# The cross-attention stage ahead of a six-layer transformer: inputs in quarters, three batches in flight, norm per batch, tables on GpSimd

### What does this kernel compute?

```python
# x, ctx: (8, 256, 128); six layers, 16 heads of 64, window 32
def xattn(x, w1, v1, w2):                  # all three are ctx, one set per batch
    h1 = einsum('eth,efh->etf', x, w1)
    h2 = einsum('eth,efh->etf', x, v1)     # equal to h1 here
    return einsum('etf,efh->eth', gelu(h1) * h2, w2)

x = x + tanh(g_xattn[0]) * xattn(layernorm(x), ctx, ctx, ctx)
t = layernorm(x)
for i in range(6):
    t = attn_layer(shift_tokens(t), Wqkv[i], q_scale[i], k_scale[i], Wo[i]) + t
    t = ffn_layer(shift_tokens(t), ln_g[i], ln_b[i], W1[i], b1[i], W2[i], b2[i]) + t
x = x + tanh(g_ffn[0]) * t
# attn_layer: q, k l2-normalized, times scale, rotary with per-position tables
# (cos, sin, a decay), then attention in windows of 32 that also see the one before
```

### Which lines change?

The input x comes in four quarters on SyncE's queue, the context in four quarters on ScalarE's queue, followed there by the first layer's QKV weights; the six scales of a kind come in one transfer. The identity and the gates have semaphores of their own. The copies of the context are dropped. TensorE's order holds three batches in flight. The second norm is made batch by batch, its powers on GpSimd too, and the rotary tables are made by GpSimd, those of layers 1 to 5 after the last power.

```diff
--- before.py
+++ after.py
@@ tiles
+        cosc = sb("cosc", [P, TILES * 2 * DH])
+        sinc = sb("sinc", [P, TILES * 2 * DH])
...
@@ SyncE
-            sp.dma_start(X1[:, :, :], x_v).then_inc(x_in, 16)
-            sp.dma_start(CTX, ctx_v).then_inc(ctx_in, 16)
-            for l in range(DEPTH):
-                sp.dma_start(QS[:, l, 0:DH], wide(q_scale[l:l + 1, :], 0, P)).then_inc(scale_in, 16)
-                sp.dma_start(QS[:, l, DH:2 * DH], wide(k_scale[l:l + 1, :], 0, P)).then_inc(scale_in, 16)
-            sp.dma_start(ident[:, :], c_ident).then_inc(const_in, 16)
+            for i in range(4):
+                sp.dma_start(X1[:, quarter(i), :], x_v[:, quarter(i), :]).then_inc(x_in[i], 16)
+            sp.dma_start(ident[:, :], c_ident).then_inc(ident_in, 16)
+            sp.dma_start(gates[:, 0:1], wide(g_xattn.rearrange("(a n) -> a n", a=1), 0, P)).then_inc(gates_in, 16)
+            sp.dma_start(gates[:, 1:2], wide(g_ffn.rearrange("(a n) -> a n", a=1), 0, P)).then_inc(gates_in, 16)
+            sp.dma_start(QS[:, :, 0:DH], wide(q_scale.rearrange("(a l) d -> a l d", a=1), 0, P)).then_inc(scale_in, 16)
+            sp.dma_start(QS[:, :, DH:2 * DH], wide(k_scale.rearrange("(a l) d -> a l d", a=1), 0, P)
+                         ).then_inc(scale_in, 16)
+            sp.dma_start(cosc[:, :], c_cos).then_inc(const_in, 16)
+            sp.dma_start(sinc[:, :], c_sin).then_inc(const_in, 16)
+            sp.dma_start(mask[:, :, :].rearrange("p t n -> p (t n)"), c_mask).then_inc(const_in, 16)
...
-                for third in range(3):
-                    load_qkv(l, third)
+                if l:
+                    for third in range(3):
+                        load_qkv(l, third)
...
@@ TensorE (the old `first`, shown above, is removed)
+            def turn_in(b):
+                if not 0 <= b < NB:
+                    return
+                pe.wait_ge(f_xn, b + 1)
+                if b % 2 == 0:
+                    pe.wait_ge(ctx_in[b // 2], 16)
+                after(pe, f_ev, b - 1)
+                for t in range(TILES):
+                    tr(TQ[b % 2][:, t * P:(t + 1) * P], Y[:, b * TILES + t, :], ident[:, :])
+                    last = tr(TQ[b % 2][:, SEQ + t * P:SEQ + (t + 1) * P], CTX[:, b * TILES + t, :], ident[:, :])
+                last.then_inc(f_tr, 1)
+
+            def hidden(b):
+                if not 0 <= b < NB:
+                    return
+                pe.wait_ge(f_ev, b + 1)
+                after(pe, f_u, b - 1)
+                for f in range(TILES):
+                    last = mm(FP[b % 2][:, f * SEQ:(f + 1) * SEQ], XCT[b % 2][:, SEQ + f * P:SEQ + (f + 1) * P],
+                              XCT[b % 2][:, 0:SEQ], start=True, stop=True)
+                last.then_inc(f_h, 1)
+
+            def mixed(b):
+                if not 0 <= b < NB:
+                    return
+                pe.wait_ge(f_u, b + 1)
+                after(pe, f_x1, b - 1)
+                for t in range(TILES):
                     for f in range(TILES):
+                        last = mm(KB[b % 2][:, t * D:(t + 1) * D],
+                                  Us[b % 2][:, f * SEQ + t * P:f * SEQ + (t + 1) * P], CTX[:, b * TILES + f, :],
+                                  start=(f == 0), stop=(f == TILES - 1))
+                last.then_inc(f_o, 1)
+
+            pe.wait_ge(ident_in, 16)
+            for b in range(NB + 3):
+                turn_in(b)
+                hidden(b - 1)
+                mixed(b - 3)
+
+            pe.wait_ge(const_in, 16 * 5)
...
@@ ScalarE (the old `first` is removed)
-            act.wait_ge(const_in, 16 * 8)
+            for i in range(4):
+                act.dma_start(CTX[:, quarter(i), :], ctx_v[:, quarter(i), :]).then_inc(ctx_in[i], 16)
+            for third in range(3):
+                cols = slice(third * INNER, (third + 1) * INNER)
+                act.dma_start(Wqkv[:, 0, cols], wqkv[0, :, cols]).then_inc(wqkv_in, 16)
+            act.wait_ge(gates_in, 16 * 2)
             f(tg[:, :], gates[:, :], ACT.Tanh).then_inc(tanh_done, 1)
+
+            def evac_in(b):
+                if not 0 <= b < NB:
+                    return
+                act.wait_ge(f_tr, b + 1)
+                after(act, f_h, b - 1)
+                f(XCT[b % 2], TQ[b % 2][:, :], ACT.Copy).then_inc(f_ev, 1)
+
+            def gelu_in(b):
+                if not 0 <= b < NB:
+                    return
+                act.wait_ge(f_h, b + 1)
+                after(act, f_u, b - 1)
+                f(Gs[b % 2], FP[b % 2], ACT.Gelu).then_inc(f_gelu, 1)
+
+            for b in range(NB + 1):
+                evac_in(b)
+                gelu_in(b - 1)
+            act.wait_ge(const_in, 16 * 5)
             f(maskb[:, :, :], mask[:, :, :], ACT.Copy).then_inc(bf_done, 1)
             f(identb[:, :], ident[:, :], ACT.Copy).then_inc(bf_done, 1)
...
@@ VectorE (the old `means`, `first`, table loop and last norm are removed)
+            def batch_stats(b):
+                for i in range(b * TILES, (b + 1) * TILES):
                     last = dve.bn_stats(BSa[:, i, :], X1[:, i, :])
                 last.then_inc(f_stats, 1)
+            def batch_means(b):
+                for i in range(b * TILES, (b + 1) * TILES):
                     last = dve.bn_aggr(MVa[:, i, :], BSa[:, i, :])
                 last.then_inc(f_mv, 1)
+            def normalize(b, done):
+                for i in range(b * TILES, (b + 1) * TILES):
+                    last = ts(Y[:, i, :], X1[:, i, :], MVa[:, i, 0:1], RVa[:, i:i + 1], ALU.subtract, ALU.mult)
+                last.then_inc(done, 1)
+
+            def quarter_stats(i):
+                dve.wait_ge(x_in[i], 16)
+                batch_stats(2 * i)
+                batch_stats(2 * i + 1)
+                dve.wait_ge(f_stats, 2 * i + 2)
+                batch_means(2 * i)
+                batch_means(2 * i + 1)
+
+            def quarter_in(i):
+                dve.wait_ge(f_rv, i + 1)
+                normalize(2 * i, f_xn)
+                normalize(2 * i + 1, f_xn)
+
+            quarter_stats(0)
+            for i in range(4):
+                if i < 3:
+                    quarter_stats(i + 1)
+                quarter_in(i)
+
+            def product(b):
+                if not 0 <= b < NB:
+                    return
+                dve.wait_ge(f_gelu, b + 1)
+                after(dve, f_o, b - 1)
+                tt(Us[b % 2], FP[b % 2], Gs[b % 2], ALU.mult).then_inc(f_u, 1)
+
+            def residual(b):
+                if not 0 <= b < NB:
+                    return
+                dve.wait_ge(f_o, b + 1)
+                stt(out=X1[:, batch(b), :], in0=KB[b % 2][:, 0:TILES * D].rearrange("p (t d) -> p t d", t=TILES),
+                    scalar=tg[:, 0:1], in1=X1[:, batch(b), :], op0=ALU.mult, op1=ALU.add).then_inc(f_x1, 1)
+                dve.wait_ge(f_x1, b + 1)
+                batch_stats(b)
+                dve.wait_ge(f_stats, NB + b + 1)
+                batch_means(b)
+
+            def normed(b):
+                if not 0 <= b < NB:
+                    return
+                dve.wait_ge(f_rv, 4 + b + 1)
+                normalize(b, y_ready)
+
             dve.wait_ge(tanh_done, 1)
+            for b in range(NB + 3):
+                product(b)
+                residual(b - 2)
+                normed(b - 3)
...
+                if i == 0 and n % NB == 0:
+                    dve.wait_ge(tab_done, layer(n) + 1)
...
@@ GpSimd
+            def inverse_in(i):
+                pool.wait_ge(f_mv, 2 * i + 2)
+                power(RVa[:, quarter(i)], MVa[:, quarter(i), 1], f_eps, i, f_rv)
+
+            def inverse_x1(b):
+                pool.wait_ge(f_mv, NB + b + 1)
+                power(RVa[:, batch(b)], MVa[:, batch(b), 1], f_eps, 4 + b, f_rv)
+
+            def tables(l):
+                qs = QS[:, l, :].rearrange("p (c s d) -> p c s d", c=2, s=2)
+                for t in range(TILES):
+                    cols = slice(t * 2 * DH, (t + 1) * 2 * DH)
+                    tt(TA[:, l, cols], cosc[:, cols], QS[:, l, :], ALU.mult)
+                    last = tt(TB[:, l, cols].rearrange("p (c s d) -> p c s d", c=2, s=2),
+                              sinc[:, cols].rearrange("p (c s d) -> p c s d", c=2, s=2),
+                              qs[:, :, ::-1, :], ALU.mult)
+                last.then_inc(tab_done, 1)
+
+            for i in range(4):
+                inverse_in(i)
             for i in range(2):
                 last = pool.memset(BAND[i][:, :, :], 0.0)
             last.then_inc(zeroed, 1)
-            for k in range(2):
-                pool.wait_ge(f_mv, k + 1)
-                power(RVa[:, :], MVa[:, :, 1], f_eps, k, f_rv)
+            pool.wait_ge(scale_in, 16 * 2)
+            pool.wait_ge(const_in, 16 * 5)
+            tables(0)
+            for b in range(NB):
+                inverse_x1(b)
+            for l in range(1, DEPTH):
+                tables(l)
```

(45 more changed lines are left out.)

### What does the profiler show before the change?

How to read it: one execution, slowest core, us unless ns; L and a number is a source line. 1 busy time by engine, 2 the same in 40 slices (tenths; PEclk the granted TensorE clock), 3 DMA queues, 4 the chain that set the end, 5 groups by cost and what they waited for, 6 DMA issues and landing times.

```text
span 1650.2 us, 51636 instructions
## 1 busy us (share of the span) xinstructions
PE 1546.2 (94%) x21440; PEld 1108.4 (67%) x21440; DVE 1357.2 (82%) x2253; ACT 1118.3 (68%) x1947; POOL 1138.4 (69%) x1115
## 2 busy tenths in 40 slices
PE   2679999999999999999999999999999999999985
PEld 2336677777767667776776776777677677777764
DVE  3688898888888889888988888888898888888862
ACT  2256776776777677677767767777776776777762
POOL 1268677768767767776776777677677667777750
PEclk9899999999999999999999999999999999999998
DMA  6001111112112111211211121121122111112111
GB/s 201 0 16 35 26 36 39 26 34 54 39 39 59 42 26 37 64 39 38 59 30 26 49 65 39 41 47 26 38 59 55 38 34 42 26 28 48 26 31 45
DMA packets 53216, 70.36 MB, mean 43 GB/s; under 512 B 14836, under 2 KB 25848, under 8 KB 52984
## 3 DMA queue, kind: packets, MB, share of 16 engines
q1 hardware_dynamic: 52984, 67.05, 16.4%
HBM read 18.77 MB, written 1.05 MB: 12 GB/s over the span
## 4 chain that ended last, share of the span: by engine, by line
PE 90%; issue 3%; DVE 3%; ACT 1%; POOL 1%; SPq 1%; DMA 0%; POOLq 0%; DVEq 0%; ACTq 0%
PE KB L430 30%; PE TQ L446 11%; PE M L502 10%; PE SP L463 8%; PE M L536 7%; PE TQ L487 7%; PE TQ L489 6%; PE M L550 4%; PE SP L456 3%; PE M L521 1%; POOL T L1015 1%; PE M L407 1%; PE SP L335 1%; PE M L512 1%; PE M L513 0%
## 5 line engine op out<-in xcount | busy, mean ns | idle before, releaser
L1004 POOL TENSOR_TENSOR T<-T 128x512 f32<-128x512 f32 x384 | 481.3, 1274 | 204.1 <-DVE T L853 204.0
L430 PE MATMUL KB<-Wqkv,YT 128*128 128x512 f32 x1152 | 568.8, 603 | 14.6 <-DVE T L853 7.8
L1015 POOL TENSOR_TENSOR T<-T,RN 128x512 f32<-128x512 f32 x384 | 388.4, 1043 | 18.0 <-DVE RN L824 18.0
L850 DVE TENSOR_TENSOR T<-KB,TA 128x512 f32<-128x512 f32 x384 | 262.0, 682 | 116.7 <-ACT SQ L704 110.2
L704 ACT ACTIVATE SQ<-KB 128x512 f32<-128x512 f32 x384 | 229.0, 596 | 147.6 <-PE KB L430 145.7
L430 PEld LDWEIGHTS KB<-Wqkv,YT 128*128 128x128 f32 x1152 | 196.6, 191 | 137.2 <-issue 84.8
L990 POOL TENSOR_TENSOR PB<-PB,RS 128x1024 f32<-128x1024 f32 x96 | 182.7, 1903 | 134.0 <-DVE RS L907 134.0
L853 DVE TENSOR_TENSOR T<-KB,TB 128x512 f32<-128x512 f32 x384 | 260.9, 679 | 0.0
L864 DVE TENSOR_REDUCE SSQ<-SQ 128x8 f32<-128x512 f32 x384 | 249.5, 670 | 4.7 <-ACT SQ L704 2.5
L446 PEld LDWEIGHTS TQ<-ident,T 128*128 128x128 f32 x1536 | 177.1, 141 | 100.5 <-issue 89.7
L681 ACT ACTIVATE QT<-TQ 128x512 f32<-128x512 f32 x192 | 109.6, 596 | 176.1 <-PE TQ L446 175.9
(11 more groups left out here) (82 smaller groups left out, 2028.5 us busy)
## 6 DMA issues: line engine op xcount, KB each, us to landing
BAND<-PT SPq DMA_DIRECT2D x720, 64.0 KB, 2.0
Wqkv<-in_L_ffn_Wqkv SPq DMA_DIRECT2D x18, 512.0 KB, 4.0
Wo<-in_L_ffn_Wo SPq DMA_DIRECT2D x6, 512.0 KB, 4.5
W<-in_L_ffn_W SPq DMA_DIRECT2D x6, 341.0 KB
W<-in_L_ffn_W SPq DMA_DIRECT2D x12, 64.0 KB
out<-Y SPq DMA_DIRECT2D x1, 768.0 KB, 4.2
out<-Y SPq DMA_DIRECT2D x1, 256.0 KB, 3.9
W<-in_L_ffn_W SPq DMA_DIRECT2D x6, 42.5 KB
```

The source lines that it names most:

```text
L430: mm(KB[(i + 1) % 2][:, :], YT[:, t * P:(t + 1) * P], Wqkv[:, layer(n) % 2, c * CH:(c + 1) * CH], start=True, stop=True).then_inc(chunk_mm, 1)
L850: tt(T1[:, (8 * n + i) % T1S, :].rearrange("p (k d) -> p k d", k=HPC), raw.rearrange("p (k d) -> p k d", k=HPC), wide(TA[:, layer(n):layer ...
L1004: tt(v, v, T2[:, (8 * n + i) % T2S, :], ALU.add).then_inc(added, 1)
L1015: tt(v, v, wide(r.rearrange("p (h a) -> p h a", a=1), 2, DH), ALU.mult).then_inc(qk_ready, 1)
```

### What were the times without the change?

| what | value |
|---|---|
| time, median of 3 runs | 1650.7 us (1650.62 to 1652.69) |
| time of the profiled execution | 1652.43 us |
| its span in the profile | 1650.2 us |
| TensorE busy | 1546.2 us (94%) |
| VectorE busy | 1357.2 us (82%) |
| GpSimd busy | 1138.4 us (69%) |
| ScalarE busy | 1118.3 us (68%) |
| first slices of 41 us, TensorE busy in tenths | 2, 6, 7, 9, 9 |

### What was expected?

The prediction took the stage ahead of the 48 pipelined steps to lie wholly on the path. Inputs 12, batches 7 and tail 5 us sum to 24, less 2 set against: 1628.5 us forecast, range 1621 to 1637.

### What happened to the run time?

New time over old: 0.9821, so faster.

| what | before | after |
|---|---|---|
| time, median of 4 runs | 1650.66 us | 1620.73 us (1619.66 to 1624.30) |
| ratio | | 0.9821, 95% interval 0.9803 to 0.9838 |
| time of the profiled execution | 1652.43 us | 1620.28 us |
| its span | 1650.2 us | 1618.5 us |
| TensorE busy | 1546.2 us | 1544.5 us |

A forecast was written before the change was run, and what follows sets the result against it.

The forecast's parts named there:

- First step: Stage ahead of the 48 pipelined steps: lies wholly on the path to the end; first QKV matmul at 68.74 us before.
- Second step: Wait for inputs and tables before the first transpose: it starts at 11 to 13 us, not 24.48, about 12 us earlier.
- Third step: Batches of the stage: three in flight hide the waits, 3.0 us each instead of 3.89, 7 us less over eight.
- Fourth step: Tail from last residual to first QKV matmul: 7.4 us falls to about 2.5 with norms per batch, 5 us less.
- Fifth step: Set against the gain, 2 us: VectorE normalizes four quarters before its first product; GpSimd's last tables end after rotary additions are wanted.
- The stated danger: GpSimd's tables and powers cost double, weights delay inputs, the whole gain is eaten: 1655 us; chance of slower 0.02.

### Why the direction was right and the size fell short

**The main cause.** The conditioning stage lies wholly in front of the layers, and what was cut from it showed in the end: the first QKV matmul starts at 38.46 us instead of 68.74, 30.3 us earlier, and the time fell from 1650.66 to 1620.73 us. The largest part comes from the order of the batches on TensorE and ScalarE and from the dropped copies of the context. With the old order and the copies put back, and all else as changed, the kernel took 1642.17 us (0.9931 of before, where the change has 0.9821), and the first norms of the layers (the end of the Q and K norms of the first step) came 18.1 us later. With the old order alone they came 6.6 us later; the other 11.5 us came with the copies. Some 6 us of these are the longer period of eight batches (3.89 instead of 3.15 us), the rest falls in the first batches, where the first copy waits behind the gates and the pair of h matmuls takes 2.07 us for three batches, where it took 2.08 once and then 1.13 without the copies. Copies in the new order were not tried. The transfers (5.2 us), the tables (6.4) and the norm per batch (5.7), each put back alone, cost less; the four overlap, since they add to 35.4 us against 30.6.

The forecast was 22 us and the first QKV matmul came 30.3 us earlier. Of the 8.3 us between them 3.9 lie in the batches, 2 in what was set against the gain, 1.4 in the inputs and tables and 1.0 in the tail.

**First step: the stage is all on the path.** Right. TensorE's busy time hardly moved (1546.2 to 1544.5 us), and the lead at the end of the stage, 30.6 us at the first step's norms, is 31.8 us at the last step's.

**Second step: inputs and tables, about 12 us, with the first transpose at 11 to 13 us.** Right, a little low: it starts at 11.12, 13.4 us earlier. By the first norms of the layers, putting back the old transfers costs 5.2 us and the old place of the tables 6.4, together 11.6. The start of use is later than the first transpose, though: ScalarE waits for the gates, which landed at 13.78 (4.47 + 9.31), and evacuates first at 13.91, 11.7 us earlier than the 25.60 of before.

**Third step: the batches, 3.0 us each, 7 us less.** This is the term that was mis-sized. VectorE's products follow each other at 2.28 us, and the batches, from the first transpose to the end of the last residual, took 25.98 us instead of 36.87: 10.9 us less. Two errors lie in it. The estimate took 6.83 us of TensorE's busy time in 10 us, 2.7 us a batch, for TensorE's need. But that busy time was measured in a stage full of waits, where each small group of matmuls shows its own end; with its queue full TensorE needs 2.19 us a batch (from one pair of h matmuls at 21.48 to the next at 23.67) and is busy for 10.00 us of 10. And it put the gain on three batches in flight. With two in flight, and the transposes still ahead of the last batch's h, the first norms come 0.9 us later and the ratio to before is the same 0.9821. What counts is that a batch's evacuation runs while TensorE does another batch's h and output. With transposes last TensorE stands idle for 0.69 us in front of each h pair, waiting for the evacuation, and a batch takes 3.15 us; with the copies, which wait for the output matmuls of two batches back, 3.89.

**Fourth step: the tail, 5 us.** Right in size: 7.39 us became 1.36, 6.0 us less. But it is not all gain, since the norms per batch also hold the last residual back. With the norm at the end again (time 1626.03 us) the last residual ended at 34.54 instead of 37.10 and the first QKV matmul started 3.75 us later; the first norms of the layers came 5.7 us later, as the sixteen normalizations took 6.67 us and the first rotary product stood behind them.

**Fifth step: 2 us set against it.** Nothing of it showed. GpSimd's last 20 table operations run from 38.98 to 47.24 us, the 8 us that were estimated, and its first rotary addition comes 8.8 us after the first QKV matmul where it came 4.2 after before. But the clamp of the first step, which follows the additions, comes 19.6 us after that matmul (58.05) and 19.9 before (88.67): the gaps between the additions took all of it. With the tables on VectorE again it takes the same 21.81 us from the first QKV matmul to the first norms of the layers. VectorE's normalizing of all four quarters held the first product back by about 1 us (the first GELU ended at 17.26, the product started at 18.39), but the chain of waits runs through TensorE there, with the h pair of 17.47, four transposes and the h pair of 19.28 behind one another, so that little of it reached the path.

**The stated danger,** that tables, powers and late weights eat the whole gain, did not arise: a power for two columns takes 0.71 us, and VectorE waited 1.1 us in all for powers in the first 40 us. The first QKV matmul waited for ScalarE's evacuation (0.85 us) and not for weights.

### What carries over to other kernels?

A short stage in which each engine waits for the next is judged by the chain of one item, not by busy shares: list what follows what for a batch, and move the work of another batch, or drop a copy, where TensorE waits; depth alone brought 0.9 us here, the order and the dropped copies together 18. Busy time of TensorE in a stretch with gaps overstates what it needs (2.7 us against 2.19). Here the stage in front of the pipeline passed its whole gain on (30.3 us at its end, 29.9 in the time), and the gaps of the first layer step took 8 us of work of an engine that was not yet needed.

### What was not expected of the hardware?

- VectorE's four normalizations of the last quarter took 4.55 us, from 13.92 on, where those of the quarter before took 1.08; GpSimd's fill of the band buffers ran at the time, from 13.84 for 3.98 us. Before the change that fill ran from 1.59 to 5.56, when VectorE had nothing to do. Sixteen such normalizations took 4.19 us alone and 6.67 beside GpSimd's tables. The Trainium skill, "Advanced Engine Details and Errata", Mode Summary, says that VectorE's second port to SBUF is shared with GpSimd, and that GpSimd's instructions and those of VectorE that use two ports block each other. The trace agrees on VectorE's side, with 4.55 against 1.08 us; the fill took no longer than before, and no row shows whether these normalizations used two ports. What an earlier fill would bring was not tried.
- The gates, 0.5 KB, landed 9.31 us after their issue, where they took 2.57 us before, and 2.59 with the old transfers put back. Now 1.5 MB of QKV weights from the other queue, and the quarters, were on the way; which of them held the gates was not tried. The Trainium skill, "DMA: Bandwidth & Descriptors", Issuing engines are not separate DMA queues, says that transfers of different engines run on the same 16 DMA engines and interleave; the 9.31 us fit this.
- TensorE's first matmuls went at half the rate: the h pair took 2.07 us at 14.55 and 1.03 from 21.48 on. Before the change it took 2.07 us for the first two batches, and with the copies put back for the first three. The clock row of the profile shows 1.00 for these stretches all the same, so that here the durations tell more than the clock. Later the row does show it. With the tables on VectorE again TensorE stood idle for 3.86 us, and the h pair behind that took 2.05 us at a granted clock of 0.50 (23.90 to 26.00), the lower level of 1.2 GHz. In the changed kernel the granted clock was 0.56 from 38.40 to 42.00, mostly that level, after TensorE had waited 2.20 us, worked 0.41 and waited 0.85.
